# Turning v by two full-array transposes instead of fp32 products with an identity in a row tile

## What was changed

ScalarE copies all 128 rows of the first half of `prep_bank` (keys and values) into `vT_sb`, in place of rows 64 to 127. TensorE turns each of the two blocks of 128 columns with one transpose over the full array, into 128 columns each of the second half of `prep_bank`, of which the last 64 are v. ScalarE copies only those 64 columns of each block to `v_sb`.

```diff
                     act.wait_ge(v_mm, nth(b))
-                    act.activation(vT_sb[DK:P, :], prep_bank[DK:P, 0:SEQ], ACT.Copy).then_inc(kv_done, 1)
+                    act.activation(vT_sb[:, :], prep_bank[:, 0:SEQ], ACT.Copy).then_inc(kv_done, 1)
 
                 def v(b, par):
                     act.wait_ge(v_mm, nth(b + 1))
-                    act.activation(v_sb[:, par, :], prep_bank[:, SEQ:SEQ + TB * DK], ACT.Copy).then_inc(v_done, 1)
+                    act.activation(v_sb[:, par, :].rearrange("p (t n) -> p t n", t=TB),
+                                   prep_bank[:, SEQ:2 * SEQ].rearrange("p (t n) -> p t n", t=TB)[:, :, DK:P], ACT.Copy).then_inc(v_done, 1)
...
                     pe.wait_ge(kv_done, nth(b + 1))
                     for t in range(TB):
-
-                        i = pe.matmul(prep_bank[:, SEQ + t * DK:SEQ + (t + 1) * DK], vT_sb[DK:P, t * P:(t + 1) * P],
-                                      ident[DK:P, DK:P], start=True, stop=True)
+                        i = pe.transpose(prep_bank[:, SEQ + t * P:SEQ + (t + 1) * P], vT_sb[:, t * P:(t + 1) * P], ident[:, :])
                     i.then_inc(v_mm, 1)
```

## The computation

```python
q = (Q @ W_q).reshape(B, Sq, 16, 64).transpose(0, 2, 1, 3)
k = K @ W_k          # K and V are both the context, (16, 256, 256)
v = V @ W_v          # (16, 256, 64)
scores = jnp.einsum('bhqd,bkd->bhqk', q, k) / jnp.sqrt(64.)
scores = jnp.where(causal, scores, NEG_INF)
attn = jax.nn.softmax(scores, axis=-1)
out = jnp.einsum('bhqk,bkd->bhqd', attn, v)
out = out.transpose(0, 2, 1, 3).reshape(B, Sq, 16 * 64) @ W_o
x = x + jnp.tanh(g_xattn[0]) * out
```

## The kernel as it stood

| | before |
|---|---|
| median of 3 runs | 934.1 us (932.27 to 934.88) |
| profiled execution: its time / its span | 933.85 us / 932.1 us |
| mean granted TensorE clock | 0.982 |
| TensorE busy (share of the span) | 863.7 us (93%) |
| ScalarE busy | 655.6 us (70%) |
| VectorE busy | 619.8 us (66%) |
| GpSimd busy | 485.4 us (52%) |

### One profiled run, no edit

The page is one execution under the profiler, slowest core; times in us unless marked ns, Lnnn a source line. Parts: engine busy times, 40 slices in busy tenths (PEclk is TensorE's granted clock), DMA queues, the critical chain, the costliest instruction groups (busy, mean ns, idle before and its releaser), DMA issues. The chain is left out here.

```text
span 932.1 us, 22999 instructions
## 1 busy us (share of the span) xinstructions
PE 863.7 (93%) x6914; PEld 722.9 (78%) x6914; DVE 619.8 (66%) x2230; ACT 655.6 (70%) x1816; POOL 485.4 (52%) x989
## 2 busy tenths in 40 slices
PE   4899999999999999999999679996999996899996
PEld 3699989998899898989998556664899993566664
DVE  2466666666666666666665656654788875999994
ACT  3677777777777777777777448752555543899896
POOL 2655355535553555355544343362555524788883
PEclk9799999999999999999999989998999998999999
DMA  8200000000000000040000000000111100011001
GB/s 215 62 24 2 24 23 23 0 23 23 23 0 23 23 23 0 23 145 12 0 1 2 19 4 1 1 1 13 37 43 34 34 1 1 1 36 35 33 27 57
DMA packets 26548, 24.89 MB, mean 27 GB/s; under 512 B 5248, under 2 KB 25856, under 8 KB 26496
## 3 DMA queue, kind: packets, MB, share of 16 engines
q1 hardware_dynamic: 26208, 24.26, 8.5%
q10 hardware_dynamic: 288, 0.00, 0.0%
HBM read 20.06 MB, written 4.19 MB: 26 GB/s over the span
## 5 line engine op out<-in xcount | busy, mean ns | idle before, releaser
L391 POOL TENSOR_SCALAR probs<-probs,rowinv 128x128 f32<-128x128 f32 x256 | 95.2, 372 | 165.5 <-DVE rowinv L560 164.1
L466 ACT ACTIVATE probs<-probs,negmax 128x256 f32<-128x256 f32 x256 | 127.8, 499 | 0.0
L392 POOL TENSOR_SCALAR probs<-probs,rowinv 128x256 f32<-128x256 f32 x256 | 122.5, 478 | 0.0
L706 PE MATMUL banks<-ident,probs 128*128 128x128 f32 x768 | 109.0, 278 | 1.9 <-POOL probs L392 1.9
L560 DVE RECIPROCAL rowinv<-rowsum 128x4 f32<-128x4 f32 x128 | 22.5, 176 | 129.9 <-ACT probs L466 129.9
L554 DVE CUSTOM_DVE_ANT_0 probs<-banks,mask 128x256 f32<-128x256 f32 x256 | 107.3, 419 | 0.0
L693 PE MATMUL banks<-k_sb,q_sb 64*128 64x256 f32 (+1 forms) x1024 | 101.5, 338 | 3.3 <-ACT q_sb L457 2.6
L464 ACT ACTIVATE probs<-probs,negmax 128x128 f32<-128x128 f32 x256 | 100.6, 393 | 0.8 <-DVE negmax L554 0.8
L693 PEld LDWEIGHTS banks<-k_sb,q_sb 64*128 64x128 f32 x1024 | 85.5, 187 | 18.1 <-issue 11.6
L720 PE MATMUL banks<-probsT,v_sb 128*64 128x256 f32 (+1 forms) x1024 | 97.5, 332 | 1.3 <-DVE probsT L564 1.3
L706 PEld LDWEIGHTS banks<-ident,probs 128*128 128x128 f32 x768 | 87.3, 143 | 5.9 <-POOL probs L392 3.2
(11 more groups left out here) (241 smaller groups left out, 2435.5 us busy)
## 6 DMA issues: line engine op xcount, KB each, us to landing
x_all<-in_x_dram SPq DMA_DIRECT2D x16, 256.0 KB, 2.7
ctx_sb<-in_ctx_dram SPq DMA_DIRECT2D x16, 256.0 KB, 2.9
ctx<-in_ctx_dram SPq DMA_DIRECT2D x16, 256.0 KB, 2.6
out_dram<-x_all SPq DMA_DIRECT2D x16, 256.0 KB, 2.1
raw<-in_L_xattn_W_q_dram SPq DMA_DIRECT2D x1, 1024.0 KB, 7.5
raw<-in_L_xattn_W_o_dram SPq DMA_DIRECT2D x1, 1024.0 KB, 10.0
raw<-in_L_ffn_w_gate_dram SPq DMA_DIRECT2D x1, 1024.0 KB, 7.7
raw<-in_L_ffn_w_up_dram SPq DMA_DIRECT2D x1, 1024.0 KB, 10.2
```

What stands on the lines that cost most here:

```text
L391: pool.tensor_scalar(probs[:, r, 0:P], probs[:, r, 0:P], rowinv[:, r, 0:1], 1.0, ALU.mult, ALU.mult)
L392: pool.tensor_scalar(probs[:, r, P:BLK], probs[:, r, P:BLK], rowinv[:, r, 1:2], 1.0, ALU.mult, ALU.mult).then_inc(norm_done, 1)
L466: act.activation(probs[:, r, P:BLK], probs[:, r, P:BLK], ACT.Exp, bias=negmax[:, r, 1:2], scale=-1.0, accum_out=rowsum[:, r, 1:2]).then_in ...
L706: i = pe.transpose(pT_bank[h][:, n * P:(n + 1) * P], probs[:, r, c:c + P], ident[:, :])
```

## Measured

About level: a run takes 0.33% less time than it did.

The kernel after takes 930.36 us (median of 19 runs, 929.12 to 934.36) against 934.08 us before (19 runs, 931.07 to 936.47). The ratio is 0.9967 with a 95% interval of 0.9955 to 0.9979, so 3.1 us less, with 2.0 to 4.2 us as bounds (1 - ratio, times 934.08).

The account below looks back on a forecast made before the run. The prediction took TensorE as the bound where the change acts. From 934.1 us it subtracted 2.2 us for 15 loop batches and 0.4 us for the prologue, giving 931.5 us, expected between 929.2 and 934.0 us.

Parts of the forecast that it names:

- 2.2 us in the loop over the batches: Loop: a saving of 0.145 us per batch on TensorE gives 2.2 us in the 15 batches turned there.
- 0.4 us in the prologue: Prologue: the first batch's turn stands alone, its four passes take 1.11 us; two transposes save 0.3 to 0.4 us.
- The prices on TensorE: Turn of v: full-array transposes cost 0.12 us each, as at the context's turn; scores and turn fall from 1.90 to 1.755 us.
- a switch of 0.09 us: Between scores and turn: going from row tiles to full array costs 0.09 us, paid behind the old turn, ahead of the new.
- the 0.145 us of the forecast: Scores and turn in the loop: two transposes in place of four passes save TensorE 0.145 us per batch.
- what TensorE is spared there counts in full: From 392.0 to 399.0 us: TensorE, busy 7.00 of 7.00 us, is the bound, so its savings shorten the kernel fully.
- costs nothing: ScalarE's copies: they still cover the same 256 and 128 columns, so the change there adds no time.
- The feared way to the other side: Loop: full-array transposes wait for the last scores, weight load unhidden; over 0.25 us a batch gives about 936 us; slower: 0.06.

## Looking back

### Why the prediction was right, and where it wasn't

The forecast was 931.5 us, 2.6 us less than before: 2.2 us in the loop over the batches and 0.4 us in the prologue, where the first batch is prepared. Measured were 930.36 us and 3.1 us less (2.0 to 4.2). The time lay in the range; one step of the reasoning was wrong, one price was slightly off, and part of the gain came from a place that was not in the sum.

**Main cause.** In the loop, two parts of the change have to come together. The turn of v (its transposition on TensorE, once a batch) shrinks from four fp32 passes to two transposes, and ScalarE's copy of 128 rows in place of 64 lets what stands behind it start 0.13 us earlier. In the step of the turn TensorE computes scores, turns v, transposes the probabilities of two heads, and goes on to the projection. The second head has first to be normalised by GpSimd, at the end of a chain that begins with that copy (exponentials, statistics, inverse root, normalisation). The projection starts at the later of two times, counted from the start of the scores: TensorE's own work, 2.53 us with the old turn and 2.36 us with the new one, and the end of GpSimd's normalisation + 0.36 us, which is 2.59 us with the old copy and 2.47 us with the wide one. So the kernel before stood at 2.59 us and the one after at 2.46 us, and the period of a batch fell from 31.12 to 31.00 us, 1.75 us over the 14 periods between the second and the last turn. With the new turn alone and the old copy the period was 31.14 us; with the wide copy alone and the old turn it was 31.07 us. To that comes the first batch, ahead of the loop, where the turn lies open: from the turn to the first query product it took 1.15 in place of 1.57 us, 0.42 us less. These two are 2.2 us of the 3.1 us measured.

**The prices on TensorE came close.** The prediction took a full-array transpose at 0.12 us from the turn of the context, and a switch of 0.09 us from the row tiles to the full array that would move from behind the turn to ahead of it. The scores did grow from 1.42 to 1.51 us and the turn shrank from 0.48 to 0.27 us: 1.78 us together, where 1.755 was forecast. Behind a turn in the row tile the switch showed as 0.06 us: with nothing to wait for, the six transposes took 0.63 us there and 0.57 us behind a full-array turn. So TensorE's own saving was 0.17 us a batch, a little more than the 0.145 us of the forecast. That it comes from fewer passes, not from the full array, showed when the two were parted: two transposes in the row tile took 0.21 us, four fp32 passes over the full array 0.55 us.

**The step that failed: "what TensorE is spared there counts in full".** TensorE showed as busy for 7.00 of 7.00 us from 392 to 399 us, but in the step of the turn it was already waiting, 0.06 us in the mean of the kernel before and 0.10 us in the kernel after. The wait differs from batch to batch. In the kernel before, the six transposes behind the turn were recorded as 0.89 us long in one batch, which is the 0.82 us of those behind the turn of the context and little more than the switch; in the next they were 0.98 us long (at 305.73 us), and there the wait shows. With the turn cut by 0.27 us (transposes in the row tile, old copy) those six stretched to 1.15 us and the period stayed at 31.12 us. The Trainium skill, "Perfetto Trace Analysis", section "Identifying the Most-Contended Engine", says that the busy share of matmuls is no good measure of how near TensorE is to its limit. This trace agrees: in the run with the new turn alone, TensorE was busy for 419.56 of 420.00 us from 60 to 480 us, with 0.25 us of waiting in each batch's step of the turn.

**The second part of that step: the wide copy "costs nothing".** It costs nothing in length (0.38 us either way), but it saves ScalarE 0.12 us: behind a copy of 64 rows the next operation, over 128 rows, started 0.40 us after the copy's start, behind one of 128 rows 0.28 us after. That gain is what let the shorter turn count. So the loop's 2.2 us came close (1.75 us over 14 periods, 1.9 us over 15) by a path that the prediction had not seen, and that it came close is luck; had the change kept the old copy in the loop, the same reasoning would have forecast 2.2 us there for nothing. The Trainium skill, "ScalarE: Activation LUTs", section "What ACT_TABLE_LOAD costs", has back-to-back ACTIVATEs overlap by about 93 ns, among figures for tiles of 128 rows. Behind the wide copy the trace agrees, with 0.38 - 0.28 = 0.10 us; behind the copy of 64 rows it shows no overlap at all.

**What was not in the sum: the clock in the first 40 us.** The prologue's 0.4 us was right for the turn itself (0.42 us). But from the first turn to the second the kernel took 38.51 us, not 40.47, 1.96 us less. TensorE's granted clock stood at half from about 28 to 38 us before and only from about 28 to 32 us after. What counts is the work that such a stretch falls on. Before, it took in the 12 query products of the first step of the loop, which lasted 2.84 us in place of 1.59, and the last transposes and the products with v around them (0.25 and 0.20 us more): 1.7 us in all. After, it fell mostly on the scores and the turn of the context, behind which TensorE still stood idle for 0.33 us until GpSimd released the transposes. The length of the first turn (up to the first query product) doesn't decide this alone. In the three kernels where it was 1.15 us the 12 products took 1.6 us; in the four where it was 1.57 us or more they took 2.1 to 2.8 us, but where it was shortest, 0.90 us with transposes in the row tile, they took 2.56 us.

And one and the same kernel is found on both sides. On one chip, in 35 runs, the kernel before took 931.1 us in the mean of the 14 runs with a granted clock of 0.987 over the whole run, and 934.4 us in the 14 runs with 0.982. The kernel with the new turn in the first batch alone took 930.7 us in its 8 runs at 0.987: 0.3 us less at the same clock, close to the turn's own gain. That its median was 1.2 us lower comes in the main from the shares: 10 of its 12 runs stood at 0.985 or 0.987, against 18 of 35 before. So what goes beyond 2.3 us (1.9 in the loop, 0.42 in the first turn) in the 3.1 us is probably the clock. It isn't settled: each kernel has one trace, the interval of the 3.1 us reaches from 2.0 to 4.2, and whether the shorter first turn makes the good case more frequent, or only met it more often in these runs, stays open.

The feared way to the other side, that full-array transposes stall behind the row-tiled scores, was no more than the 0.09 us already counted.

### What to carry to other kernels

Before an engine that shows as fully busy is taken for the bound, look for a place where the same group of instructions surely waits for nothing, and compare. Here that is the last batch: from scores to projection 2.53 us there and 2.59 us in the loop, so 0.06 us was a wait. A place with another neighbour misleads, since six transposes took 0.57 us behind a full-array turn and 0.63 us behind a row-tiled one without any wait. Then look at the engine that releases the group, and follow its chain back; the change here paid in the loop only because one line that looked like a mere convenience shortened that chain. Where two parts of a change act on two sides of such a meeting point, try each alone: their gains don't add (0.06 us for the copy, -0.02 us for the turn, 0.12 us for both).

### What the runs showed of the hardware

- ScalarE: behind a copy of rows 64 to 127 (64x256, 0.38 us) the next copy over 128 rows starts 0.40 us after its start, behind a copy of 128x256 (also 0.38 us) 0.28 us after. Copying twice the rows was the quicker way.
- TensorE: a transpose of fp32 is one record where an fp32 product is two. In the row tile two transposes held the engine for 0.21 us where two products took 0.48 us; over the full array 0.27 against 0.55 us.
- TensorE: the scores in row tiles hold the engine for 1.42 us when the next operation stays in a row tile, and for 1.51 us when it needs the full array. Six full-array transposes take 0.63 us behind a turn in a row tile and 0.57 us behind one over the full array.
- The granted clock: runs of one kernel on one chip took 931.1 us in the mean at 0.987 and 934.4 us at 0.982. Totals that differ by one or two microseconds can be due to that, and the period in the loop is the surer measure.
